# A rare fourth tile per expert: prepared one expert ahead, multiplied with x as the stationary operand

## What was changed

`over` is now run once straight in its branch, and only a fifth and later tile in the loop. Its tokens are found (`find_over`) and its rows gathered (`gather_over`) for every expert, during the expert before, whether or not there is a fourth tile. In its products x, and later the hidden values, stand still as weights: W1 streams by 512 columns instead of x by 128, the hidden values come out with tokens on partitions and are turned by TensorE. `find` counts tile t from column 128 t on. At the start of a round each of the three first gathers starts when its own tokens are found, the counts of expert 0 no longer wait for those of all experts, and the counts are broadcast to all partitions after the first gathers have landed. The numbers of dummy products change.

```diff
 def overflow(eng, L, e, start, tile, more=None):
+    if e == 0:
+        eng.wait_ge(s_table, L + 1)
     end = eng.value_load(table[L][0:1, e + 1:e + 2], ...)
     with eng.If(end > start):
-        with eng.Fori(start, end) as g:
-            tile(g)
+        tile(start)
+        with eng.If(end > start + 1):
+            with eng.Fori(start + 1, end) as g:
+                (more or tile)(g)
...
 # sync
+for t in range(M):
+    sp.wait_ge(s_xin[t], 16 * (E * L + 1))
 for e in (1, 0, 2):
     load_counts(e)
...
 # gpsimd
+def gather_over(L, k, start):
+    pool.wait_ge(s_oi, start + k)
+    pool.sem_inc(s_begun)
+    gather(xin_ov[:], zg[L], idx_ov[:, 0:1], s_ox)
+    gather(wsel_ov[:], wt[L], idx_ov[:, 0:1], s_ox)
...
-pool.wait_ge(s_idx, first + 1)
 for t in range(M):
+    pool.wait_ge(s_idx0, M * L + t + 1)
     gather(xin[:, t, :], zg[L], token(first, t), s_xin[t])
...
     for t in range(M):                       # after the branch of expert k
         ...
+        if t == 0 and e + 1 < E:
+            gather_over(L, k + 1, start)
...
 # scalar, in over
-for fb in range(KF):
-    ...
-    act.activation(tmp[:, fb % 2, 0:P], h_ps[:, fb % 3, 0:P], ACT.Silu)
-    act.activation(hT_ov[0][:, fb * P:(fb + 1) * P], h_ps[:, fb % 3, 0:P], ACT.Silu).then_inc(s_osilu, 1)
+for h in range(HALVES):
+    act.wait_ge(s_oh, g * HALVES + (h + 1))
+    act.activation(hid_ov[:, h * 512:(h + 1) * 512], h_ps[:, h, :], ACT.Silu).then_inc(s_osilu, 1)
+for h in range(HALVES):
+    act.wait_ge(s_oht, g * HALVES + (h + 1))
+    split_hi(hT_ov[0][:, h * 512:(h + 1) * 512], over_bank(h), s_ohh)
...
 # tensor, in over
 pe.wait_ge(s_os, g)
 turn(xt_ps[:, 0, :], xin_ov[:, 0:D], s_ot)
+idle(5)
 pe.wait_ge(s_oxl, g)
-for fb in range(KF):
-    dst = h_ps[:, fb % 3, 0:P]
-    for kd in range(KD):
-        pe.matmul(dst, w1_part(0, kd, fb), xT_ov[0][:, c], ...)   # 128 columns, three of these
+for h in range(HALVES):
+    product(h_ps[:, h, :], [([xT_ov[i][:, kd * P:(kd + 1) * P] for i in range(2)],
+                             [w1_half(i, kd, h) for i in range(2)]) for kd in range(KD)], s_oh)
+for h in range(HALVES):
+    pe.wait_ge(s_osilu, g * HALVES + (h + 1))
+    turn(over_bank(h), hid_ov[:, h * 512:(h + 1) * 512], s_oht)
+    idle(4, W2)
...
 # tensor, ahead of round 1 (and of round 0, alike)
-    idle(38)
+    idle(42)
...
-            if i == min(tiles[-1] + 4, n_tiles) and q < NQ - 1:
+            if i == tiles[-1] + (2 if q == NQ - 2 else 3):
                 running(L, q)
+                if q < NQ - 2:
+                    running_all(L, q)
+    idle(5)
     running(L, NQ - 1)
-    idle(20)
+    idle(8)
+    running_all(L, NQ - 2)
+    idle(3)
+    running_all(L, NQ - 1)
+    idle(4)
 for t in range(M):
     turn_x(first, t)
-    idle(5)
+    idle(5 if t == M - 1 else 3)
...
 # vector
-ins = dve.tensor_scalar(junk[:, t, :], cb[:, k % E % 3, :], slot_f[:, t:t + 1], 0.0, ...)
+ins = dve.tensor_scalar(junk[:, t, t * P:], cb[:, k % E % 3, t * P:], slot_f[:, t:t + 1], float(t * P), ...)
...
+def find_over(k, start):
+    if k > 0:
+        dve.wait_ge(s_ox, start * 32 + (k - 1) * 32)
+        dve.nop()
+    dve.wait_ge(s_oend, start)
+    step(dve.tensor_scalar(junk[:, 0, MT:], cb[:, k % E % 3, MT:], slot_f[:, M:M + 1], float(MT), ...))
+    ...                                      # four instructions of one column
...
-take_e0(L, q - 2)
-take_counts(L, q - 2)
+take_e0(L, q - 1)
+take_counts(L, q - 1)                        # only up to q = NQ - 2; the rest after take_e0(L, NQ - 1)
...
 take_y(k, 0)
 if more:
     x_lo(k + 1, 0)
+    find_over(k + 1, start)
 take_y(k, 1)
```

More of the change, by code:

```diff
@@ L102, in adj_ffn_program @@
         z_in = hT_flat.bitcast(F32)
+        hid_ov = zT[:].rearrange("p b n -> p (b n)")
         w_norm = sb("w_norm", [P, D], F32)
@@ L224, in adj_ffn_program @@
         s_ct = sem("counts_taken")
+        s_idx0 = sem("tokens_of_first_expert_found")
         s_idx = sem("tokens_found")
@@ L255, in adj_ffn_program @@
         s_osilu = sem("overflow_silu")
+        s_oht = sem("overflow_hidden_turned")
+        s_ohh = sem("overflow_hT_hi")
         s_ohl = sem("overflow_hT_lo")
@@ L263, in adj_ffn_program, with w1_half, over_bank @@
         OVER = n_tiles - M
+        HALVES = F // 512
         def w1_part(h, kd, fb):
             return W1[:, h, kd * F + fb * P:kd * F + (fb + 1) * P]
+        def w1_half(i, kd, h):
+            return W1[:, i, kd * F + h * 512:kd * F + (h + 1) * 512]
+        def over_bank(h):
+            return h_ps[:, 2, :] if h == 0 else xt_ps[:, 0, :]
         def w2_part(h, kf):
@@ L275, in rows_of, with overflow @@
             return last_rows if i == n_tiles - 1 else P
-        def overflow(eng, L, e, start, tile):
+        def overflow(eng, L, e, start, tile, more=None):
+            if e == 0:
+                eng.wait_ge(s_table, L + 1)
             end = eng.value_load(table[L][0:1, e + 1:e + 2], min_val=1, max_val=1 + LOOPS * E * OVER)
             with eng.If(end > start):
-                with eng.Fori(start, end) as g:
-                    tile(g)
+                tile(start)
+                with eng.If(end > start + 1):
+                    with eng.Fori(start + 1, end) as g:
+                        (more or tile)(g)
+                with eng.Else():
+                    pass
             with eng.Else():
@@ L285, in overflow @@
             return end
-        def first_overflow(eng, L):
-            eng.wait_ge(s_table, L + 1)
-            return eng.value_load(table[L][0:1, 0:1], min_val=1, max_val=1 + LOOPS * E * OVER)
         ctx.enter_context(nc.allow_non_contiguous_dma(reason="columns of single values"))
@@ L435, in _ @@
             pool.nop().then_inc(s_oend, 1)
+            def gather_over(L, k, start):
[3 more added lines that the diff above has]
+                gather(wsel_ov[:], wt[L], idx_ov[:, 0:1], s_ox)
+            start = 1
             for L in range(LOOPS):
@@ L457, in _ @@
                         pool.wait_ge(s_sumst[b], 16 * ((n_tiles + 1 - b) // 2))
-                start = first_overflow(pool, L)
                 for e in range(E):
                     k = first + e
+                    if e == 0:
+                        gather_over(L, k, start)
                     if e + 1 < E:
@@ L475, in over @@
                     def over(g):
[L476 to L479, removed]
                         pool.wait_ge(s_oyt, g)
@@ L487, in over, with first_over, more_over @@
                         pool.nop().then_inc(s_oend, 1)
-                    start = overflow(pool, L, e, start, over)
+                    def first_over(g):
+                        over(g)
+                        pool.sem_inc(s_begun)
+                        gather(xin_ov[:], zg[L], every[:, 0:1], s_ox)
+                        gather(wsel_ov[:], wt[L], every[:, 0:1], s_ox)
+                        pool.wait_ge(s_ox, g * 32 + (k + 1) * 32)
+                        pool.sem_inc(s_begun)
+                    def more_over(g):
+                        gather_over(L, k + 1, g)
+                        over(g)
+                    start = overflow(pool, L, e, start, first_over, more_over)
                     for t in range(M):
@@ L566, in silu @@
                 act.activation(hT[:, 0, fb * MT:(fb + 1) * MT], h_ps[:, fb % 3, 0:MT], ACT.Silu).then_inc(s_hh, 1)
-            act.nop().then_inc(s_osilu, KF)
+            act.nop().then_inc(s_osilu, HALVES)
+            act.nop().then_inc(s_ohh, HALVES)
             act.wait_ge(s_made, 1)
@@ L642, in over @@
                         split_hi(xT_ov[0], xt_ps[:, 0, :], s_oxh)
-                        for fb in range(KF):
[L644 to L648, removed]
-                            act.activation(tmp[:, fb % 2, 0:P], h_ps[:, fb % 3, 0:P], ACT.Silu)
-                            act.activation(hT_ov[0][:, fb * P:(fb + 1) * P], h_ps[:, fb % 3, 0:P], ACT.Silu
+                        for h in range(HALVES):
+                            act.wait_ge(s_oh, g * HALVES + (h + 1))
+                            act.activation(hid_ov[:, h * 512:(h + 1) * 512], h_ps[:, h, :], ACT.Silu
                                            ).then_inc(s_osilu, 1)
-                    if e == 0:
-                        start = first_overflow(act, L)
+                        for h in range(HALVES):
+                            act.wait_ge(s_oht, g * HALVES + (h + 1))
+                            split_hi(hT_ov[0][:, h * 512:(h + 1) * 512], over_bank(h), s_ohh)
                     start = overflow(act, L, e, start, over)
@@ L680, in turn_bank, with idle @@
                 return y_ps[:, 0, :] if n >= n_tiles and n % 2 == 0 else xt_ps[:, 0, :]
-            def idle(n):
+            def idle(n, w=W1):
                 for _ in range(n):
-                    pe.matmul(y_ps[:, 1, :], W1[:, 0, 0:P], W1[:, 0, 0:512], start=True, stop=True)
+                    pe.matmul(y_ps[:, 1, :], w[:, 0, 0:P], w[:, 0, 0:512], start=True, stop=True)
             def turn_z(n):
```

(105 more changed lines are left out.)

## The computation

```python
x = x + adj @ (layernorm(x) @ weight) + bias
z = layernorm(x)
for _ in range(2):                                    # LOOPS
    zn = z * rsqrt(mean(z * z) + 1e-6) * norm_w
    combine = weights(zn)                             # [1354, 8], two non-zero values per row
    h = silu(einsum('td,efd->tef', zn, w1))           # w1: 8 x 1024 x 512
    y = einsum('tef,edf->ted', h, w2)                 # w2: 8 x 512 x 1024
    z = z + einsum('ted,te->td', y, combine)
out = x + z
```

## Baseline

| | before |
|---|---|
| time, median of 3 (lowest to highest) | 840.31 us (839.34 to 841.42) |
| profiled execution: time, span | 839.86 us, 838.0 us |
| busy: TensorE, VectorE, ScalarE, GpSimd | 782.1, 521.5, 341.9, 218.1 us |
| granted clock of TensorE, mean of the span | 0.968 |
| share of TensorE in the chain that ended last | 75% |
| further tiles run (`over`) | one, in the second round |
| gathers of x, issue to landing, min/median/max | 3.4/4.0/9.2 us |

### Profiler output for the unedited kernel

How to read it: one execution, slowest core, us unless ns; L and a number is a source line. 1 busy time by engine, 2 the same in 40 slices (tenths; PEclk the granted TensorE clock), 3 DMA queues, 4 the chain that set the end, 5 groups by cost and what they waited for, 6 DMA issues and landing times.

```text
span 838.0 us, 11070 instructions
## 1 busy us (share of the span) xinstructions
PE 782.1 (93%) x4002; PEld 688.3 (82%) x4002; DVE 521.5 (62%) x956; ACT 341.9 (41%) x602; POOL 218.1 (26%) x164
## 2 busy tenths in 40 slices
PE   5999999979999999999999988999993999999995
PEld 3778788668989889898897868898893989889894
DVE  6836765548668686686854366686863058686641
ACT  3424433424436344363444533364441316344340
POOL 0000000104252441424412530534413022431502
PEclk9999999989999999999999989999996599999998
DMA  6664454727665766657654962767661046665312
GB/s 233 154 206 174 180 195 165 260 88 227 172 166 157 194 211 161 166 157 196 190 144 128 223 120 74 220 168 180 228 158 51 2 128 171 187 211 146 56 23 38
DMA packets 54799, 132.13 MB, mean 158 GB/s; under 512 B 13680, under 2 KB 13680, under 8 KB 54720
## 3 DMA queue, kind: packets, MB, share of 16 engines
q1 hardware_dynamic: 40592, 102.27, 36.0%
q0 software_dynamic: 14128, 28.82, 19.6%
HBM read 104.13 MB, written 26.94 MB: 156 GB/s over the span
## 4 chain that ended last, share of the span: by engine, by line
PE 75%; DVE 13%; DMA 4%; issue 2%; ACT 2%; DVEq 1%; POOL 1%; SPq 0%; POOLq 0%; ACTq 0%
PE h_ps L818 10%; PE h_ps L820 10%; PE h_ps L819 10%; PE y_ps L861 8%; PE y_ps L863 8%; PE y_ps L862 8%; DVE W L883 4%; PE y_ps L672 4%; PE xt_ps L667 4%; PE y_ps L674 4%; PE y_ps L673 4%; PE y_ps L685 2%; DMA xin<-z_rows,idx 2%; DVE hT L883 2%; PE h_ps L704 2%
## 5 line engine op out<-in xcount | busy, mean ns | idle before, releaser
L818 PE MATMUL h_ps<-area,W 128*128 128x384 f32 x512 | 171.5, 335 | 0.3 <-issue 0.3
L820 PE MATMUL h_ps<-area,W 128*128 128x384 f32 x512 | 171.3, 334 | 0.0
L819 PE MATMUL h_ps<-area,W 128*128 128x384 f32 x512 | 171.2, 334 | 0.0
L883 DVE TENSOR_TENSOR W<-raw,W 128x1024 fp32r<-128x1024 f32 (+1 forms) x132 | 157.0, 1204 | 21.4 <-ACT W L501 21.4
L501 ACT CAST W<-raw 128x1024 fp32r<-128x1024 f32 (+1 forms) x132 | 130.2, 1035 | 81.7 <-PE y_ps L863 78.9
L861 PE MATMUL y_ps<-W,hT 128*128 128x512 f32 x384 | 152.1, 396 | 0.3 <-DVE hT L883 0.3
L863 PE MATMUL y_ps<-W,hT 128*128 128x512 f32 x384 | 150.2, 391 | 0.0
L862 PE MATMUL y_ps<-W,hT 128*128 128x512 f32 x384 | 150.0, 391 | 0.0
L423 POOL DMA_INDIRECT xin<-z_rows,idx x48 | 61.1, 1273 | 330.3 <-DMA z_rows<-zbuf 162.7
L565 ACT ACTIVATE tmp<-h_ps 128x384 f32<-128x384 f32 x128 | 63.0, 492 | 116.6 <-PE h_ps L820 116.0
L883 DVE TENSOR_TENSOR hT<-tmp,hT 128x384 fp32r<-128x384 f32 x128 | 71.3, 558 | 55.9 <-ACT hT L566 55.9
(11 more groups left out here) (165 smaller groups left out, 1026.8 us busy)
## 6 DMA issues: line engine op xcount, KB each, us to landing
raw<-w SPq DMA_DIRECT2D x128, 512.0 KB, 4.8
raw<-adj_t SPq DMA_DIRECT2D x11, 704.0 KB, 4.2
z_rows<-zbuf SPq DMA_DIRECT2D x22, 256.5 KB, 3.4
cb<-counts SPq DMA_DIRECT2D x16, 352.0 KB, 5.5
raw<-x SPq DMA_DIRECT2D x11, 256.0 KB, 3.4
half<-x SPq DMA_DIRECT2D x11, 256.0 KB, 2.6
out<-half SPq DMA_DIRECT2D x11, 256.0 KB, 3.8
hT<-z_rows SPq DMA_DIRECT2D x11, 256.0 KB, 5.2
```

What stands on the lines that cost most here:

```text
L818: pe.matmul(dst, w1_part(0, kd, fb), xT[0][:, kd, :], start=(kd == 0), stop=False)
L819: pe.matmul(dst, w1_part(0, kd, fb), xT[1][:, kd, :], start=False, stop=False)
L820: mm = pe.matmul(dst, w1_part(1, kd, fb), xT[0][:, kd, :], start=False, stop=(kd == KD - 1))
L883: dve.tensor_tensor(dst, src, hi.bitcast(F32), ALU.subtract).then_inc(ready, 1)
```

## Expected

TensorE was taken as gapless between experts, with gains at the further tile (minus 20) and ahead of rounds (minus 4, 2 and 1.5). With about 1 added, minus 26.5, some expected lost: 815 us, 8 in 10 between 806 and 826.

## Timing with the edit

Run time went down by 1.0%.

The changed kernel takes 831.62 us (831.03 to 832.02), the kernel before 840.18 us in the same runs (839.34 to 841.42): ratio 0.9896, 95% interval 0.9879 to 0.9914, that is 8.6 us or 1.0% faster. The profiled execution has a span of 829.7 us against 838.0, at a mean granted clock of 0.981 against 0.968.

A forecast was written before the change was run, and what follows sets the result against it.

The forecast's parts named there:

- what is added falls under the second product, off the path: VectorE search of some 2 us and two gathers per expert: hidden, except about 1 us in expert 0, round 0.
- The further tile: Last split of hidden values to the expert's second product: some 41 us before, 21 taken after, minus 20.
- The idle stretch: TensorE's wait at the further tile: shrinks to about 4 us, near where the clock fell before.
- the 30 of a low clock: Further tile: about 30 us if the clock falls, 512-column products then taking 0.43 us; 19 if it stays 1.00.
- The first gathers: Ahead of rounds: last gather 4 to 5 us, minus 4 and minus 2; round 1 tokens sooner, net minus 1.5.
- the added dummy products: Ahead of round 1: four more dummies cost 0.9 us, against about 2.5 us from the first gather coming sooner.
- The way to slower that was named: Search between two evictions holds TensorE 2 us in 14 experts, low-clock tile saves only 11: 845 us; slower 0.03.

The follow-up runs named there:

- the two repairs: Changed kernel with combine weights after the third block again: 819.29 us; with the further tile's two gathers behind expert 1's x: 831.42 us; both: 813.19 us.

## Afterwards

### Why the prediction was wrong

The forecast was 815 us (806 to 826); measured were 831.6. It named the gains rightly and missed a wait that ate two thirds of them.

The main cause of the measured outcome: the change halves the time of the one further tile and shortens the start of both rounds, 33.6 us together, and gives 22.2 us back in expert 0 of the two rounds, mainly because the combine weights are made after the sixth block of its W1 product instead of the third. GpSimd waits for the stored weights before it comes to the gathers of expert 1's x, and TensorE stood 10.3 and 10.0 us for that x. With this one step put back the kernel took 819.3 us and 13.5 of the 22.2 us were gone; with the further tile's two gathers moved behind expert 1's as well, 813.2, and 18.8 were gone. The late step alone, put into the kernel before, made it 17.3 us slower. It acts in two ways. With the weights still late, but the gathers of expert 1 put ahead of the wait for them, the kernel took 823.5 us: 8.1 are the queue. The other 10.3 down to 813.2 go with the late store, which runs the loads of W2 and W1 together: beside them the gather took 6.7 us to land, and 3.6 where the weights were early and it started at the same point of expert 0.

The Trainium skill, "PSUM — Partial Sum Buffer", section "Engine vs sequencer instructions", says that GpSimd's queue is strictly first in, first out. By that rule a gather whose tokens are known still waits for whatever stands ahead of it, and the trace agrees: tokens found at 193.7 us, gather at 202.24.

Point by point:

- The step that failed: "what is added falls under the second product, off the path", with about 1 us in expert 0 of round 0. It priced the added search and gathers by their length and in a running expert. In expert 0 the order of the steps is another: the weights are stored there, and the wait for them stands in the queue ahead of the next x. The measured price was 10.9 us in round 0, where 1 had been forecast, and 11.3 in round 1, where none had. The forecast gave the later making of the weights no term at all, though it is part of the change. With the weights early and the order of the gathers put right, 2.9 us remained in round 0 and 0.5 in round 1; in round 0 the added search stands on VectorE ahead of the search for expert 1's tokens and takes 1.9 us. No run took the search out.
- The wait costs more than its length. In round 0 TensorE waited 10.3 us where it had waited 1.4, and the stretch grew by 10.9; the clock, at 1.00 while it worked, averaged 0.83 in the window from 198 to 202 us and stood at 0.50 from 202 to 210, so the first eight products after the wait took 0.43 us each instead of 0.23.
- The further tile: forecast minus 20 us, measured minus 23.5. The idle stretch came out short (2.6 us), the clock stayed at 1.00, and the tile took 17.7 us where 19 had been counted for that case; the forecast had taken 21, a little towards the 30 of a low clock.
- The first gathers: forecast minus 4 us in round 0 and minus 3.5 in round 1 (gathers and tokens, less the added dummy products), measured minus 6.3 and minus 3.8. The last gather landed in 3.9 us instead of 8.6 in round 0. That holding the counts back caused this is argued from the two traces; no run put them ahead again.
- The way to slower that was named, the search holding TensorE up by 2 us in each of 14 experts, did not come: experts 1 to 7 of round 0 took 224.3 us against 225.4. Its own terms also give about 850 us and not the 845 named: 840 and 28 more, less 11 at the tile and 7.5 ahead of the rounds. Only after the expert with the further tile did the search make TensorE wait, 0.6 us.
- A cost that was not forecast: TensorE pauses about 1 us ahead of the second product in four experts, 3.9 us in all, with nothing that the profile shows as what it waits for. In the kernel before there is none; all four variants of the changed kernel that were run have it, 3.9 to 5.1 us. It stands where the branch around the further tile is passed over. In these four experts a packet of the queue that the profile calls instruction (q8) starts 0.6 to 2.0 us after the pause, and in the other twelve none starts in the first 2 us of the second product; whether the loading of instructions makes the pause is not shown. What makes it was not tried, nor was the rest of the 2.7 us that the last four experts and the end took longer.

### What to carry to other kernels

When a step is moved later on an engine that has the time, follow its product: a queue that waits for it holds up what stands behind that wait, however ready that is (here tokens found at 193.7 us, their gather at 202.24). Read the order in the queue that issues the transfers, not only the chain of the engine that computes. And one late transfer can push bulk loads together, so that a gather which then starts sooner gains little by it: started 2.5 us sooner it was there 1.7 us sooner, and the time stayed the same. In these runs the two repairs were worth 12.3 and 0.2 us alone and 18.4 together.

### What the runs showed of the hardware

A gather of 128 rows of 2 KB landed in 3.6 us where the bulk loads lay apart, with the DMA share at 0.55 and 190 GB/s in the window from 194 to 198 us (weights early, the gather ahead of the further tile's). It took 6.7 us when it started into the loads, with the share at 0.99 to 1.03 and 298 to 417 GB/s in the windows from 194 to 202 us (weights late, the gather ahead of the wait for them). The gathers are issued by GpSimd and the loads by SyncE. The Trainium skill, "DMA: Bandwidth & Descriptors", section "Issuing engines are not separate DMA queues", says that DMAs run on the same 16 engines and interleave whichever engine started them; the trace agrees as far as a gather of GpSimd took 6.7 us beside SyncE's loads instead of 3.6.
